# A fused four-layer graph network: the first layer's messages laid out with pairs on partitions, and the attention's input matmuls in four row tiles

### What is the reference?

```python
# layer 0: one filter per pair (i, j)
g = exp(coeff * (adj[i, j] - offsets)**2)              # 64 Gaussians per pair
h = softplus(g @ W1.T + b1) - ln2                      # 128 per pair
Wf = (h @ W2.T + b2) * adj                             # 128 per pair
y[i] = sum_j (r[j] @ Wa.T) * Wf[i, j] * adj[i, j]      # so adj is squared
x = x + softplus(y @ Wd1.T + bd1, less ln2) @ Wd2.T + bd2
# layer 1: attention over pairs of hyperbolic vectors
a = silu(concat(x_self, x_loc[i, j]) @ att_w1.T + att_b1)   # 128 per pair
att = sigmoid(a @ att_w2.T + att_b2)                        # 1 per pair
out = f(sum_j att * x_loc[i, j] * mask[i, j])
# layers 2 and 3: normalised adjacency times features, then small matmuls
```

### What does the change do?

In layer 0 a message now has 128 pairs on the partitions and the 128 features along the free axis: the activations H are the stationary operand, in blocks of 128x128, and W2T moves through them. VectorE multiplies the result by `rf` alone. The sum over j and the squared adjacency become matmuls: the stationary operand is a 128x32 block that holds squared adjacency values on its diagonal positions and zeros elsewhere (GpSimd writes them in place, one `select` per tile), four of them side by side in the columns of the array, accumulating in one PSUM bank; the bias b2 goes through a small dense matmul with `adj*adj`. GpSimd's `gate`, VectorE's `total`, the round trip of the squared adjacency through HBM and its broadcast loads are gone. A chain step "n" turns the result back. In layer 1 `inputs` issues its matmuls for four row tiles in turn, into four banks, instead of for two; banks for them are six, and the fill banks of the node chains are one instead of two. One kind of table load serves Exp and Tanh, and `ORDER` is another.

```diff
-        def gate(n, half):
-            GP.tensor_tensor(by_pair(gated(k)), rf, by_pair(SQ[q % SQ_BUFS][:, n % 2 * BANK:(n % 2 + 1) * BANK]), ALU.mult
-                             ).then_inc(s_gate, 1)
+        def select(tile):
...
+            before(GP, s_sums, (tile - SEL_BUFS + 1) * BATCHES)
+            for row, part in enumerate(halves):
...
+                GP.tensor_copy(diagonal, src).then_inc(s_sel, 1)
+            GP.wait_ge(s_sel, 2 * tile + 2)

-        def messages(n):
+        def messages(m):
+
+            n, graph = m // 2, m % 2
...
             PE.wait_ge(s_ssp, n + 1)
-            for half in range(2):
-                m = 2 * n + half
-                before(PE, s_prod, m - 1)
-                for graph in range(2):
-                    last = PE.matmul(post(m)[halves[graph], :], W["W2T"][:, halves[half]], H[n % H_BUFS][:, graph, :],
-                                     start=True, stop=True)
-                last.then_inc(s_post, 1)
+            before(PE, s_prod, m - 1)
+            for b_of in range(4):
+                last = PE.matmul(post(m)[:, b_of * P:(b_of + 1) * P], H[n % H_BUFS][:, graph, b_of * P:(b_of + 1) * P],
+                                 W["W2T"][:], start=True, stop=True)
+            last.then_inc(s_post, 1)
+
+        def sums(k):
+
+            tile, batch = k // BATCHES, k % BATCHES
+            to = PS[:, Y_BANK, 0:P]
+            if batch == 0:
...
+                before(PE, s_yev, tile)
+                for c in range(4):
+                    PE.matmul(to[rows_of(c)], AT[:, 2 * tile + c // 2, c % 2 * 32:c % 2 * 32 + 32],
+                              RB[:, 2 * tile + c // 2, :], start=True, stop=True, skip_group_check=True)
+            PE.wait_ge(s_prod, BATCH * (k + 1))
+            for b_of in range(4):
+                for c in range(4):
+                    graph, half = c // 2, c % 2
+                    m = BATCH * k + 2 * half + graph
+                    last = PE.matmul(to[rows_of(c)], SEL[tile % SEL_BUFS][:, graph, 4 * batch + 16 * half + b_of, :],
+                                     PR[m % PR_BUFS][:, b_of, :], start=False, stop=True, skip_group_check=True)
+            last.then_inc(s_sums, 1)

-        def inputs(p):
+        def inputs(s):
...
-            before(PE, s_silu, p - 1)
+            before(PE, s_silu, 2 * s - 1)
             for j in range(2):
                 for u in range(2):
-                    for c in (2 * h, 2 * h + 1):
-                        last = PE.matmul(PS[:, c, (2 * j + u) * P:(2 * j + u + 1) * P],
+                    for c in range(4):
+                        last = PE.matmul(PS[:, (4 * s + c) % IN_BANKS, (2 * j + u) * P:(2 * j + u + 1) * P],
                                          ROWS[n][rows_of(c), 2 * k + u, j, :],
                                          OUTER[s % OUTER_BUFS][rows_of(c), j, u].rearrange("p a m -> p (a m)"),
                                          start=True, stop=True)

-        def product(n, half):
+        def product(m):
...
-            V.scalar_tensor_tensor(PR[q % PR_BUFS][half][:, cols_of], post(m), b2two[:, half:half + 1],
-                                   gated(m), AD, MU).then_inc(s_prod, 1)
-
-        def total(q, half):
-
-            V.wait_ge(s_prod, 2 * (2 * q + 1) + half + 1)
-            first = q * I_ROWS
-            V.tensor_reduce(yT[:, half, first:first + I_ROWS], by_pair(PR[q % PR_BUFS][half][:]), AX, AD
-                            ).then_inc(s_sum, 1)
+            before(V, s_sums, (m - PR_BUFS) // BATCH + 1)
+            rf = RFN[:, 2 * tile + m % 2, :].unsqueeze(1).broadcast_to([P, 4, P])
+            V.tensor_tensor(PR[m % PR_BUFS], post(m).rearrange("p (b f) -> p b f", b=4), rf, MU).then_inc(s_prod, 1)
```

More of the change, by code:

```diff
@@ L54 @@
 UNITS = TILES * PARTS
[L55 to L59, removed]
+BATCH = 4
+BATCHES = 2 * PARTS // BATCH
+G_BUFS, H_BUFS, PR_BUFS, SEL_BUFS = 3, 5, 8, 2
+POST_BANK, Y_BANK = 4, 6
 BLOCK, A_BLOCK = 16, 8
@@ L126, in fills_of @@
     quads = range(len(quads_of(g)))
-    return {"lead": ("w", "y", "t", "m", "d"), "pair": ("h", "g", "y") + tuple(f"r{n}" for n in quads),
+    return {"lead": ("n", "w", "y", "t", "m", "d"), "pair": ("h", "g", "y") + tuple(f"r{n}" for n in quads),
             "mix": ("u", "v", "s", "a", "z"), "last": ("l", "k", "t") + tuple(f"p{n}" for n in quads) + ("q", "e")}[name]
@@ L235, in write_program @@
     W = {n: sb("w_" + n, [P, P]) for n in ("Wd2T", "WT", "Wm1LT", "Wm1RT", "Wm2T", "Wg", "WaT", "W2T",
-                                           "Wmsg_s", "Wmsg_r", "Wub", "WsT", "WrT")}
-    Wd1 = [[sb(f"w_Wd1T{half}{graph}", [P, P]) for graph in range(2)] for half in range(2)]
+                                           "Wmsg_s", "Wmsg_r", "Wub", "WsT", "WrT", "Wd1T")}
     W1two = sb("W1two", [P, P])
@@ L240, in write_program @@
     w2sel = sb("w2sel", [P, 64])
-    b2two = sb("c_b2two", [P, 2])
     cols = {n: sb("c_" + n, [P, 1]) for n in ("b1", "bd1", "att_b1", "mlp_b1", "att_w2", "att_b2", "off",
                                               "hb2")}
-    rows = {n: sb("r_" + n, [P, P]) for n in ("bd2", "hb", "mlp_b2", "L2_b")}
+    rows = {n: sb("r_" + n, [P, P]) for n in ("b2", "bd2", "hb", "mlp_b2", "L2_b")}
     ident, norm, ones, same = sb("ident", [P, P]), sb("norm", [P, 4]), sb("ones", [P, P]), sb("same", [P, NODES])
@@ L279, in write_program @@
     gH, gU = node_rows(G[0], 0), node_rows(G[0], 6 * COLS)
-    fAV, fAB, fBT = (node_rows(GATE, n * TILES * P) for n in range(3))
+    fAV, fAB, fBT = (node_rows(SELS, n * TILES * P) for n in range(3))
     OUTER = [G[0][:, (2 + buf) * COLS:(3 + buf) * COLS].rearrange("p (j u a m) -> p j u a m", j=2, u=2, m=BLOCK)
@@ L414, in quads @@
         return PS[:, FILL_BANK + n % N_BANKS, :].rearrange("p (t d) -> p t d", d=2 * P)
[L416 to L421, removed]
+    TURNED, RF = PS[:, 4:6, :].rearrange("p b (t d) -> p (b t) d", d=P), [PS[:, n, :].rearrange("p (c d) -> p c d", d=P) for n in (6, 7, 4, 5)]
+    ONE, TWO = PS[:, FILL_BANK, 0:2 * P], PS[:, FILL_BANK, 2 * P:4 * P]
     transfers = {
@@ L425, in write_program @@
         "hb": [(rows["hb"][:], across(t["L1_gnn_b_lin"]))],
-        "ad": [(ADJ[:], spread(adj_pairs))],
+        "at": [(AT[rows_], t["adjT"].rearrange("b j i -> j b i")) for rows_ in halves],
         "wa": [(W["WaT"][:], t["WaT"])],
[L428 to L431, removed]
+        "w2": [(W["W2T"][:], t["W2T"]), (rows["b2"][:], across(t["L0_gnn_b2"]))],
+        "bias": [(W["Wd2T"][:], t["Wd2T"]), (rows["bd2"][:], across(t["L0_gnn_bd2"])), (W["Wd1T"][:], t["Wd1T"]),
                  (cols["bd1"][:], column(t["L0_gnn_bd1"]))],
@@ L588, in sp_program @@
             SP.dma_start(to, src).then_inc(d_later, 16)
-        main = {"A": each(load_adj, range(2, TILES)), "Q": each(load_squares, range(2, QUARTERS)),
-                "R": each(load_rows, range(TILES)), "M": each(load_adjacency, ["rows", "blocks"])}
+        main = {"A": each(load_adj, range(2, TILES)), "R": each(load_rows, range(TILES)), "M": each(load_adjacency, ["rows", "blocks"])}
         run("sp", main, {"lead": lead, "pair": pair, "mix": mix, "last": last})
@@ L610, in gp_program @@
         pool.before(GP)
-        for half in range(2):
-            for graph in range(2):
-                GP.memset(Wd1[half][graph][halves[1 - graph], :], 0.0).then_inc(i_zero, 1)
-                GP.wait_ge(i_zero, 2 * half + graph + 1)
-        def gate(n, half):
[L617 to L625, removed]
-            GP.tensor_tensor(by_pair(gated(k)), rf, by_pair(SQ[q % SQ_BUFS][:, n % 2 * BANK:(n % 2 + 1) * BANK]), ALU.mult
-                             ).then_inc(s_gate, 1)
+        then(GP.memset(SELS[:], 0.0))
@@ new lines, in squares_of_adjacency @@
+        def squares_of_adjacency():
+            arrived(GP, "at")
+            for row, part in enumerate(halves):
+                own, other = (AT[part].rearrange("p g (i r) -> p g i r", r=2)[:, :, :, r] for r in (row, 1 - row))
+                GP.tensor_tensor(own, own, own, ALU.mult).then_inc(s_dense, 1)
+                GP.memset(other, 0.0).then_inc(s_dense, 1)
+            GP.wait_ge(s_dense, 4)
+        def select(tile):
+            if tile == 0:
+                pool.before(GP)
+            before(GP, s_sums, (tile - SEL_BUFS + 1) * BATCHES)
+            for row, part in enumerate(halves):
+                to = SELS[part, tile % SEL_BUFS * NODES * 32:(tile % SEL_BUFS + 1) * NODES * 32]
+                blocks = to.rearrange("p (g h y) -> p (g h) y", g=2, h=2)
+                first = 32 + 2
+                src = AT[part, 2 * tile:2 * tile + 2, :].rearrange("p g (h i r) -> p (g h) i r", h=2, r=2)[:, :, :, row]
+                diagonal = blocks[:, :, row:row + 15 * first + 1:first]
+                GP.tensor_copy(diagonal, src).then_inc(s_sel, 1)
+            GP.wait_ge(s_sel, 2 * tile + 2)
@@ L629, in outer, with biased @@
+        def biased(n):
+            if n == 0:
+                GP.wait_ge(i_weights, 1)
```

(119 more changed lines are left out.)

131 lines of the change are left out of this document (46 added, 85 removed), and 34 rows, old and new, of the table ORDER.

### What does the profiler show before the change?

How to read it: one execution, slowest core, us unless ns; L and a number is a source line. 1 busy time by engine, 2 the same in 40 slices (tenths; PEclk the granted TensorE clock), 3 DMA queues, 4 the chain that set the end, 5 groups by cost and what they waited for, 6 DMA issues and landing times.

```text
span 520.4 us, 7174 instructions; the slowest of 8 cores (510.1 to 520.4 us)
## 1 busy us (share of the span) xinstructions
PE 381.6 (73%) x2392; PEld 172.6 (33%) x2392; DVE 329.2 (63%) x795; ACT 303.0 (58%) x364; POOL 230.7 (44%) x238
## 2 busy tenths in 40 slices
PE   0495788889999838819998998990679989581135
PEld 0231212222224313202223665660355656250124
DVE  5326297888787887997888547359261622428743
ACT  1785998984699987323334577573244776232211
POOL 1070286899586336617998422311162440110210
PEclk9999699999999988978999997697665985576557
DMA  7799899847993561794531450014566300100000
GB/s 166 162 187 196 165 220 204 183 117 148 221 207 77 113 130 42 144 122 89 121 82 29 65 111 2 1 41 107 82 98 97 47 1 2 30 2 0 20 1 20
DMA packets 41156, 50.08 MB, mean 96 GB/s; under 512 B 13472, under 2 KB 35360, under 8 KB 39968
## 3 DMA queue, kind: packets, MB, share of 16 engines
q1 hardware_dynamic: 41120, 49.63, 47.5%
HBM read 45.68 MB, written 3.67 MB: 95 GB/s over the span
## 4 chain that ended last, share of the span: by engine, by line
PE 38%; ACT 18%; DVE 14%; issue 12%; DMA 11%; POOL 3%; SPq 3%; DVEq 0%; POOLq 0%; ACTq 0%
PE PS L772 12%; PE PS L754 10%; DMA f_gauss<-in_adj 7%; PE PS L790 7%; ACT f_gauss L991 4%; PE PS L743 4%; ACT f_gauss L997 4%; ACT f_h L1005 3%; ACT L982 3%; DVE f_prod L1729 3%; POOL f_gate L626 2%; PE PS L820 1%; PE PS L804 1%; DMA u_d<-n_u 1%; DVE f_small L1208 1%
## 5 line engine op out<-in xcount | busy, mean ns | idle before, releaser
L626 POOL TENSOR_TENSOR f_gate<-rfT,f_sq 128x512 f32<-128x512 f32 x128 | 159.8, 1281 | 87.9 <-DMA f_sq<-adj_sq 34.4
L754 PE MATMUL PS<-f_h,w_W2T 128*64 128x512 f32 x512 | 134.1, 636 | 35.3 <-DVE f_prod L1729 32.6
L1729 DVE SCALAR_TENSOR_TENSOR f_prod<-PS,c_b2two,f_gate 128x512 f32<-128x512 f32 x128 | 93.6, 745 | 41.8 <-PE PS L754 28.6
L1005 ACT ACTIVATE f_h<-PS,c_b 128x1024 f32<-128x1024 f32 x64 | 69.8, 1113 | 60.7 <-PE PS L754 43.9
L1014 ACT ACTIVATE f_h<-PS,c_att_b 128x1024 f32<-128x1024 f32 x64 | 68.7, 1112 | 50.0 <-PE PS L772 37.4
L743 PE MATMUL PS<-f_gauss,W1two 64*128 64x512 f32 x256 | 72.8, 665 | 11.5 <-ACT f_h L1005 10.1
L1736 DVE TENSOR_REDUCE yT<-f_prod 128x16 f32<-128x1024 f32 x64 | 78.0, 1219 | 2.1
L754 PEld LDWEIGHTS PS<-f_h,w_W2T 128*64 128x64 f32 x512 | 31.3, 140 | 126.9 <-issue 83.3
L642 POOL TENSOR_TENSOR f_gauss<-a_by_i,a_by_j 128x256 f32<-128x256 f32 x64 | 38.2, 620 | 69.0 <-PE PS L772 57.9
L982 ACT ACT_TABLE_LOAD x46 | 59.0, 1283 | 1.5 <-PEq L1845 0.7
L772 PE MATMUL PS<-f_gauss 32*128 32x128 f32 x768 | 54.7, 322 | 5.0 <-issue 2.8
(11 more groups left out here) (233 smaller groups left out, 345.6 us busy)
## 6 DMA issues: line engine op xcount, KB each, us to landing
f_sq<-adj_sq SPq DMA_DIRECT2D x64, 256.0 KB, 6.2
f_gauss<-in_adj SPq DMA_DIRECT2D x14, 1024.0 KB, 13.2
f_gauss<-hw_d SPq DMA_DIRECT2D x96, 64.0 KB
f_gauss<-in_adj SPq DMA_DIRECT2D x4, 512.0 KB, 8.1
f_sq<-hw_d SPq DMA_DIRECT2D x32, 64.0 KB
hw_d<-b_xc SPq DMA_DIRECT2D x4, 256.0 KB, 3.0
hw_d<-b_sq SPq DMA_DIRECT2D x4, 256.0 KB, 3.5
x<-in_x SPq DMA_DIRECT2D x2, 256.0 KB, 4.8
```

Source lines behind the costliest of these rows:

```text
L626: GP.tensor_tensor(by_pair(gated(k)), rf, by_pair(SQ[q % SQ_BUFS][:, n % 2 * BANK:(n % 2 + 1) * BANK]), ALU.mult).then_inc(s_gate, 1)
L754: last = PE.matmul(post(m)[halves[graph], :], W["W2T"][:, halves[half]], H[n % H_BUFS][:, graph, :], start=True, stop=True)
L1005: A.activation(H[n % H_BUFS][:], pre(n), ACT.Softplus, bias=cols["b1"][:]).then_inc(s_ssp, 1)
L1729: V.scalar_tensor_tensor(PR[q % PR_BUFS][half][:, cols_of], post(m), b2two[:, half:half + 1], gated(m), AD, MU).then_inc(s_prod, 1)
```

### How long did it take before?

| | us |
|---|---|
| median of 3 runs (lowest, highest) | 529.63 (514.79, 536.33) |
| profiled execution, its own time | 522.14 |
| span of its slowest core | 520.4 |
| TensorE matmul busy | 381.6 (73%) |
| VectorE busy | 329.2 (63%) |
| ScalarE busy | 303.0 (58%) |
| GpSimd busy | 230.7 (44%) |
| TensorE clock granted, mean of that core | 0.846 of full |

### What did the forecast say?

TensorE sets the pace in the message and pair stages; Silu bounds pair steps after the change. From about 525 us, 25 us gained in the pair stage less 3 for the message stage gives 503 us, range 475 to 535.

### Faster or slower?

The changed kernel took 491.31 us (median of four, three of them between 489.27 and 491.74) where the kernel before took 525.58 us beside it (median of four, 514.79 to 536.33). The profiled execution took 489.27 us, with a span of 487.2 us on its slowest core, against 520.4 us before: 33.2 us less.

A forecast was written before the change was run, and what follows sets the result against it.

The forecast's parts named there:

- The message stage would be a draw, ending near 290 us: Message stage: TensorE's added work offsets the waits that go, so it ends near 290 us instead of 287.
- The estimate was 3.85 us: Message stage, one unit on TensorE: 2.2 us of messages, 0.65 of sums, 1 of filters; 64 units make 246 us.
- what was allowed on top: Message stage: 10 us of node matmuls and a few waits, added to 246 us of units, ending near 290.
- the waits would nearly go: Message stage: TensorE's waits nearly vanish as VectorE loses its reductions, GpSimd the gates, the DMA queue the squares.
- The row tiles would give 25 us in the pair stage: Pair stage, 32 steps: 20 us gained at full clock, some 35 at the clock seen; counted as 25 us.
- The inputs of a step were to be halved: Pair stage: four row tiles cut a step's input matmuls on TensorE from 1.65 to about 0.85 us.
- the step was to be bound by two Silus: Pair stage: with inputs halved, Silu at 2.2 us a step is the bound, where steps repeated each 2.9 us.
- the second group waits for its node chain: Pair stage: the second group still waits for its node chain, so the gain is counted as 25 us.
- The rest of the kernel would stay as it is: After the pair stage: the forecast has no term for it, so a change of 0 us is implied.
- The rival: Inputs stay 1.65 us, sums 0.8 us a unit, lower clock, message stage 25 us later: 545 us; slower by over 2%: 0.18.

### Why was the prediction right on the side and wrong on the stages?

The forecast was 503 us, range 475 to 535, faster. Measured: 491.3 us against 525.6 us. The side and the range came true, but most of the gain came from a stage that the forecast had called a draw.

**Main cause.** In the message stage TensorE no longer waits. It was busy for 211.6 of 259 us at a mean granted clock of 0.94; after the change it is busy for 232.6 of 233 us at full clock. 47 us of idling less, 21 us of work more: 26 us gained. It took two things together: the work that left, and the new order, in which VectorE does the steps of the node chains at most 12 at a time between products. The removed work alone did only a part: the kernel before without the squares' transfers took 522.8 us beside 521.6 us, without VectorE's reductions 519.9 us, and without transfers, reductions and gates 513.1 us, with the last message 19 us earlier and a wait of 9 us for VectorE's products left in its trace. And the changed kernel with VectorE's node chains put back into lumps of up to 30 steps took 521.5 us, as much as the kernel before; with VectorE's 64 reductions put back it took 502.4 us. So the work that left gave room, and the new order used it. Two things stay open. How much would come from a good order with the old work is not known; one attempt at it made the kernel slower (561.4 us). And of the 47 us, 20 lay ahead of the node chains, where taking out the transfers, reductions and gates closed 7; the other 13 were closed by parts of the change that no run took back alone: the orders of TensorE and ScalarE, the message layout itself, or the table loads on ScalarE (39 instead of 46, 1.28 us each). The longest wait there in the kernel before, 5.1 us, is for a Softplus of ScalarE.

**The message stage would be a draw, ending near 290 us** (3 us later than before): wrong, it ends at 261 us. The step that failed is the size of TensorE's work for a unit of 512 pairs of two graphs. The estimate was 3.85 us: 2.2 us of messages, 0.65 of sums, about 1 of filters, so 246 us for 64 units. Measured: the 16 message records take 1.98 us, the sums half of 1.0 us, the filters 0.96 us, so 3.45 us, or 221 us for 64: 25 us less than estimated. The price for a message came from sixteen records of the node chain that ran as two short groups of eight, 137 ns apiece with the end of each group counted in; in a steady flow they take 124 ns. The sums, guessed at 0.9 to 1.7 us for two units, came near the low end. The other 4 us of the miss are in what was allowed on top, some 16 us for node matmuls and waits, of which 12 came. That the waits would nearly go was right (0.5 us of TensorE's idling is left), but the reason given was the removed work alone, with nothing on the order: with that work gone and the chains in lumps, 20 us of waits for products and Softpluses are back.

**The row tiles would give 25 us in the pair stage**: right in kind, too large. The stage fell from 156 to 139 us. With the same matmuls issued for two row tiles in turn the changed kernel took 510.3 us and its pair stage 159 us, so the tiles are the whole of it. The inputs of a step were to be halved, from 1.65 to 0.85 us; counted the same way they take 1.10 us at full clock and 2.02 at half clock. And the step was to be bound by two Silus, 2.2 us; it repeats each 2.49 us. In the trace the inputs start 0.15 us after a first Silu (1.11 us) has freed their banks, and that Silu starts 1.23 us after the inputs before it, when these have ended, so the two add up to the 2.49 us: with six banks, a step's four overlap two of the step before. The rows name GpSimd as the releaser, which ends at the same moment; but a step near the end, when GpSimd has nothing left to do, starts 2.50 us after the one before it and names ScalarE. This is read from the trace and was not tried alone. As foreseen, the second group waits for its node chain: TensorE waits 23.1 us in one piece for it (18.2 us before), in the changed kernel's trace:

```profile
PE PS L811 <- DVE f_sel L1231: 23.1, 1, 23.1
```

**The rest of the kernel would stay as it is**: wrong. After the pairs 87 us are left where there were 77, with TensorE at a granted clock of 0.52 instead of 0.61. The forecast had no such term, though the change leaves the node matmuls one bank instead of two. The changed kernel with inputs in two row tiles has 85 us there at 0.59, so it isn't the row tiles. All five kernels with the changed layout take 85 to 87 us from the last pairs' dots to the end, and all six with the old layout 76. TensorE's last matmuls, in the kernel before and then in the changed one:

```profile
510.60 3.76 PE L820 MATMUL PS<-W,f_gauss 128*128 128x256 f32 x8 [0.69 <-ACT f_gauss L1030]
514.17 1.08 PE L804 MATMUL PS<-W,f_gauss 128*128 128x128 f32 x8
515.38 1.13 PE L804 MATMUL PS<-f_gauss,f_gate 128*128 128x128 f32 x8
```

```profile
472.07 2.04 PE L833 MATMUL PS<-W,f_gauss 128*128 128x256 f32 x4 [0.78 <-ACT f_gauss L1040]
475.14 2.05 PE L833 MATMUL PS<-W,f_gauss 128*128 128x256 f32 x4 [1.02 <-DVE x L1729]
478.12 2.08 PE L817 MATMUL PS<-W,f_gauss 128*128 128x128 f32 x8 [0.93 <-DVE x L1729]
481.51 2.05 PE L817 MATMUL PS<-f_gauss,f_sel 128*128 128x128 f32 x8 [1.31 <-DVE x L1741]
```

With one bank each group waits until VectorE has emptied the one before it, and the last groups run at half clock. From the first of these matmuls to the end of the span it is 15.1 us for 9.8, so some 5 of the 10 us are here. How they split between the bank and the clock, and what the other 5 are, was not tried.

**The rival** (weight loads not side by side in row tiles, inputs still at 1.65 us, a lower clock for a denser TensorE, 545 us) did not come: inputs fell to 1.10 us, and the clock in the message stage rose from a mean of 0.94 to 1.00. In the profiled executions the message stage was missed by 29 us, the pair stage by 8 and the end by 10, the last two against the first; so the total, forecast as 22 us less and measured as 33, came closer than its parts, by luck.

### What carries over to other kernels?

When a change takes work off engines that were not the bottleneck, ask what order of issue would use the freed time: here, with each engine working through a fixed order, long lumps of small dependent steps in front of the products, which the other engines' orders didn't fit, cost as much as the whole change gave, and the same steps at most 12 at a time left TensorE without a hole. Price a matmul that will run in a steady flow from a steady flow, not from a short group, and don't count on twice the tiles for half the time: here it was two thirds. Look at what a change takes away from other stages, such as a bank. A removed cost is shown only when the kernel without it runs faster; of the two that were removed alone here, each seen waited for in the trace, one was worth nothing and the other 1%.

### What did the runs show of the hardware?

- In the message stage a denser TensorE had a higher clock, not a lower one. In the kernel before, the granted clock was 0.83 and 0.74 in stretches where TensorE had idled for half of 20 us, and 1.00 in stretches where it was busy for 19 of 20; in the changed kernel it was 1.00 for all of the message stage's 233 us. It doesn't hold everywhere: in the pair stage of the kernel before TensorE was busy for all of 320 to 340 us at 0.67. Holes thus cost twice: the same message instructions were busy for 131.8 us in the changed kernel and for 137.7 us with the lumps.
- Weight loads of full 128x128 blocks overlapped matmuls on the same rows: in 233 us of the message stage the loads are busy 174.4 us and the matmuls 232.6 us (their ends are modelled), and a load and a matmul record of 128 columns together took 124 ns in steady flow, less than a load's own 191 ns in the trace. The Trainium skill, "TensorE: Matmul & The Clock Gate", Part 3 on packing small matmuls, says under what overlaps that a load overlaps matmuls in flight only when its row group differs; the measurement differs from that, and decides. The same part also says that a load that targets the background weight buffer is pulled ahead of matmuls in flight; the overlap seen here fits that, though no run shows which buffer a load went to.
- Going from two row tiles to four made 32 short records 1.47 times as fast (1.72 to 1.17 us at full clock), and 1.49 times at half clock (3.11 us in the kernel with two, 2.09 us with four). The Trainium skill, "TensorEngine Tiling (Array Packing)", Theoretical Speedup, names up to 4 times for four tiles and up to 2 for two. From the page's two figures one would estimate twice between them; the trace stays well below that.
